# The attention mask added on TensorE, ranks kept in SBUF for the slot pass, slot numbers brought by ScalarE, and the expert table's store waited for beside the slot pass

**Profile.** One profiled execution on the slowest core, in us unless ns is written; L12 is line 12 of the kernel. 1 busy time (PEld: TensorE's weight loads), 2 busy tenths in 40 slices (PEclk: granted clock), 3 DMA queues, 4 the chain that ended last, 5 costly groups with the idle time before them and its releaser, 6 DMA issues. The chain is left out here.

```text
span 3750.4 us, 64048 instructions
## 1 busy us (share of the span) xinstructions
PE 2475.8 (66%) x21034; PEld 1190.2 (32%) x21034; DVE 2978.3 (79%) x4334; ACT 2500.3 (67%) x1684; POOL 2345.8 (63%) x1620
## 2 busy tenths in 40 slices
PE   4661556666766767667888885566666666666666
PEld 2441112222222222235767662122222222222224
DVE  5886899999898999941433336999999999999991
ACT  1110788888888888862333335878888788777883
POOL 1220888687787878752434446776767777767771
PEclk9896888888888888876999998878787778777875
DMA  7884122222222222225888883123222222222222
GB/s 249 307 305 144 62 70 82 69 83 81 101 85 77 76 81 84 99 66 157 249 241 244 243 243 106 53 73 97 75 79 81 69 83 77 74 75 81 79 68 87
DMA packets 376226, 445.79 MB, mean 119 GB/s; under 512 B 49186, under 2 KB 291698, under 8 KB 376051
## 3 DMA queue, kind: packets, MB, share of 16 engines
q1 hardware_dynamic: 293106, 283.77, 24.1%
q0 software_dynamic: 58752, 148.46, 12.0%
q10 hardware_dynamic: 24192, 11.02, 1.1%
HBM read 239.08 MB, written 204.02 MB: 118 GB/s over the span
## 5 line engine op out<-in xcount | busy, mean ns | idle before, releaser
L1082 DVE SCALAR_TENSOR_TENSOR u_dve<-s_win,rpos,ps_here 128x512 f32<-128x512 f32 x1792 | 1197.5, 740 | 119.6 <-PE ps_l L1174 84.4
L1174 PE MATMUL ps_l<-u_dve,wsel 128*32 128x512 f32 x6144 | 955.9, 751 | 425.4 <-ACT u_dve L991 187.0
L942 POOL TENSOR_TENSOR u_pool<-s_win 128x4096 f32<-128x4096 f32 x128 | 1022.3, 7987 | 7.7 <-DMA s_win<-s_dram 5.2
L993 ACT ACTIVATE u_dve<-u_dve 128x4096 f32<-128x4096 f32 x224 | 809.9, 3616 | 54.5 <-DVE u_dve L1082 54.5
L1077 DVE TENSOR_TENSOR u_dve<-s_win,ps_here 128x4096 f32<-128x4096 f32 x160 | 703.4, 4412 | 35.9 <-PE ps_l L1174 35.8
L930 POOL DMA_INDIRECT yg<-yslot_dram,slot_now x512 | 487.0, 951 | 284.5 <-issue 147.9
L921 POOL DMA_INDIRECT xslot_dram<-xr,slot_now x512 | 498.6, 974 | 147.0 <-issue 143.6
L991 ACT ACTIVATE u_pool<-u_pool,bdmg_sb 128x4096 f32<-128x4096 f32 x128 | 474.4, 3706 | 64.1 <-POOL u_pool L942 64.1
L991 ACT ACTIVATE u_dve<-u_dve,bdmg_sb 128x4096 f32<-128x4096 f32 x128 | 474.4, 3706 | 23.9 <-DVE u_dve L1077 22.2
L1174 PEld LDWEIGHTS ps_l<-u_dve,wsel 128*32 128x32 f32 x6144 | 190.4, 126 | 858.6 <-issue 545.9
L1013 ACT ACTIVATE at_sb<-ps_u 128x512 f32<-128x512 f32 x256 | 151.2, 591 | 362.5 <-PE ps_u L1230 291.4
(11 more groups left out here) (143 smaller groups left out, 3049.3 us busy)
## 6 DMA issues: line engine op xcount, KB each, us to landing
band<-band_dram SPq DMA_DIRECT2D x32, 2048.0 KB, 7.9
xslot_dram<-zero SPq DMA_DIRECT2D x16, 2688.0 KB, 10.0
xs<-xslot_dram SPq DMA_DIRECT2D x168, 256.0 KB, 3.7
yslot_dram<-ys POOLq DMA_DIRECT2D x168, 256.0 KB, 3.3
band_dram<-ml SPq DMA_DIRECT2D x64, 512.0 KB, 5.2
we<-in_w_expert SPq DMA_DIRECT2D x336, 64.0 KB, 2.8
s_win<-s_dram SPq DMA_DIRECT2D x64, 288.0 KB, 5.8
s_dram<-s_sb POOLq DMA_DIRECT2D x16, 1024.0 KB, 4.7
```

Source lines behind the costliest of these rows:

```text
L942: pool.tensor_tensor(item_buffer(n), windows(par, ty, d0, 8), s_win[:, par, ty, PAD:PAD + TC].unsqueeze(1).to_broadcast([P, 8, TC]), ALU.s ...
L993: act.activation(u, u, ACT.Gelu).then_inc(gelu_done, 1)
L1082: last = dve.scalar_tensor_tensor(out=item_buffer(n)[:, d, :], in0=s_win[:, par, ty, d0 + d + 1:d0 + d + 1 + TC], scalar=rpos[:, d0 + d:d0 ...
L1174: last = pe.matmul(ps_l[32 * g:32 * g + 32, cgrp % 2, ty, :], wsel[:, ty, q, :], item_buffer(n)[:, d, :], start=(q == 0), stop=(q == 3))
```

**Timings so far.**

| what | value |
|---|---|
| time, median of 3 runs | 3749.31 us (3739.18 to 3751.91) |
| the profiled execution | 3751.92 us, span 3750.4 us |
| busy share of the span | DVE 79%, ACT 67%, PE 66%, POOL 63% |
| first attention stage, 380 to 1000 us | DVE 569.01 us busy of 620, ACT 521.99, POOL 502.79, PE 399.59; granted clock 0.84 |
| experts, 1700 to 2310 us | PE 487.15 us busy of 610, DVE 236.02, ACT 217.64 |
| second attention stage, 3000 to 3600 us | DVE 564.69 us busy of 600, ACT 485.04, POOL 431.69, PE 390.29; granted clock 0.79 |
| an fp32 128x128 by 128x512 matmul (line 1157), 800 to 1600 us | mean 617 ns, x40 |
| four MAX8 over 128x160 in the slot pass | 1.01 us |

**Reference program.**

```python
# x: (8, 1024, 128) f32; 16 heads, horizon 64, 160 experts, top 8
def _L0_attn_ref(x, ...):
    strain = disp_win - disp[:, :, :, None, :]          # 64 windows per token
    bond_act = gelu(strain @ W_strain + rel_emb @ W_pos)
    bond_logits = (bond_act @ W_bond)[..., 0]
    damage = sigmoid((gelu(strain @ W_dmg + b_dmg) @ W_dmg_out)[..., 0] + b_dmg_out[0])
    logits = bond_logits - 10.0 * damage
    logits = jnp.where(cmask[None, None], logits, -jnp.inf)      # the mask
    weights = softmax(logits, axis=-1)
    out = einsum('bntd,bntde->bnte', weights, val_win)
    return out.transpose(0, 2, 1, 3).reshape(B, T, C) @ W_cproj

def _L0_ffn_ref(x, ...):
    probs = sigmoid(x @ router_w.T + expert_bias)
    top_w, top_idx = top_k(probs, 8)
    top_w = top_w / (sum(top_w) + 1e-09) * 2.5
    routed = sum over the chosen experts of top_w * down_e(silu(gate_e(x)))
    return routed + silu(x @ w_gate_shared.T) @ w_down_shared.T

xn = layernorm(x)
return x + _L0_attn_ref(xn, ...) + _L0_ffn_ref(xn, ...)
```

**Patch.** The first block's mask is added in PSUM: TensorE multiplies the identity by the mask, broadcast over the heads, with start=True, and then the four transposes of the first block are written as matmuls against the identity that accumulate on it. VectorE's addition and its copy in SBUF go; the maximum and the subtraction read PSUM. The ranks of all chunks stay in one SBUF tile; their store, the loads and two of the slot pass's buffers go, and its loop is unrolled, with the eight largest written straight to `slots_all` (now f32). The copy of a step's 32 slot numbers to `slot_now` moves from VectorE's item 0 to ScalarE's item 13 of the step before. SyncE's wait for the expert table's store moves from the block of the placement into that of the slot pass.

```diff
@@ slot pass
-                            dve.wait_ge(ranks_in[u], 16 * k + 16)
...
-                            dve.tensor_tensor(rk[:, u], rk[:, u], carry[:].unsqueeze(1).to_broadcast([P, J, NE]),
-                                              ALU.add).then_inc(slot_step, 1)
...
-                                dve.max(slotf[:, u, j * TOPK:(j + 1) * TOPK], rk[:, u, j, :]).then_inc(slot_step, 1)
-                            dve.wait_ge(slot_step, (1 + J) * (it + 1))
-                            dve.tensor_copy(slots_all[:, bass.ds(it * NS, NS)], slotf[:, u]).then_inc(slots_ready, 1)
+                    def move(it):
+                        ranks = ranks_all[:, it * J:(it + 1) * J, :]
+                        dve.tensor_tensor(ranks, ranks, carry[:].unsqueeze(1).to_broadcast([P, J, NE]), ALU.add)\
+                            .then_inc(slot_moved, 1)
+
+                    move(0)
+                    for it in range(NCH):
+                        if it + 1 < NCH:
+                            move(it + 1)
+                        dve.wait_ge(slot_moved, it + 1)
+                        for j in range(it * J, (it + 1) * J):
+                            last = dve.max(slots_all[:, j * TOPK:(j + 1) * TOPK], ranks_all[:, j, :])
+                        last.then_inc(slot_sorted, 1)
@@ router pass, GpSimd
-                        pool.tensor_tensor(rank_sb[:], rank_sb[:], unchosen[:], ALU.add).then_inc(rank_masked, 1)
-                        pool.wait_ge(rank_masked, it + 1)
-                        pool.dma_start(chunk_rows(rank_dram, it), rank_sb[:]).then_inc(stored["rank"], 16)
+                        ranks = ranks_all[:, bass.ds(it * J, J), :]
+                        pool.tensor_tensor(ranks, ranks, unchosen[:], ALU.add).then_inc(rank_masked, 1)
@@ placement and slot pass, SyncE
-                    sp.wait_ge(te_stored, 16)          # in the placement's block
+                    sp.wait_ge(te_stored, 16)          # in the slot pass's block
@@ attention, ScalarE (the same function on VectorE goes)
+                    def bring(s, it, par):
+
+                        if half == 0:
+                            if some(16 * NS * it):
+                                act.wait_ge(scattered[par], 16 * NS * it)
+                                act.sem_inc(held, 1)
+                        else:
+                            if some(NS * (s - first - 1)):
+                                act.wait_ge(sum_round, NS * (s - first - 1))
+                                act.sem_inc(held, 1)
+                        act.activation(slot_now[:, par], slots_all[:, bass.ds((s - first) * NS, NS)], ACT.Copy)\
+                            .then_inc(slots_here, 1)
...
+                            if n == 13 and "i" in st and (not isinstance(s, int) or s + 1 < end):
+                                bring(s + 1, it + par, 1 - par)
...
-                                act.wait_ge(centred, s)
@@ attention, VectorE
-                            if "i" in st and n == 0:
-                                bring(s, it, par)
...
-                                if j == 0:
...
-                                    dve.tensor_tensor(ml[:, 0], logit,
-                                                      mask_t[:].unsqueeze(2).to_broadcast([P, D, HH]), ALU.add)\
-                                        .then_inc(tokens_in, 1)
-                                    dve.wait_ge(tokens_in, 4 * (s - 1) + 1)
-                                    logit = ml[:, 0]
                                 dve.tensor_reduce(mx[:, j, :], logit.rearrange("p d h -> p h d"), AX.X, ALU.max)\
                                     .then_inc(max_in, 1)
+                                if j == 0 and some(32 * (s - 1)):
+                                    dve.wait_ge(band_out, 32 * (s - 1))
                                 dve.wait_ge(max_in, 4 * (s - 1) + j + 1)
                                 dve.tensor_tensor(ml[:, j], logit, mx[:, j, :].unsqueeze(1).to_broadcast([P, D, HH]),
-                                                  ALU.subtract).then_inc(tokens_in if j else centred, 1)
+                                                  ALU.subtract).then_inc(tokens_in, 1)
@@ attention, TensorE
+                                if j == 0:
+                                    pe.wait_ge(mask_loaded, 16 * ((it if par else it - 1) + 1))
+                                    pe.matmul(ps_u[:].rearrange("p (d h) -> p d h", h=HH), ident[:],
+                                              mask_t[:].unsqueeze(2).to_broadcast([P, D, HH]), start=True, stop=False)
                                 for g in range(CH):
...
+                                    if j == 0:
+                                        last = pe.matmul(logit, tokens, ident[:], start=False, stop=(g == CH - 1))
+                                    else:
+                                        last = pe.transpose(logit, tokens, ident[:])
```

More of the change, by code:

```diff
@@ L77, in moe_attention_layer @@
         xn_dram = dram("xn_dram", (NTOK, C))
-        rank_dram = dram("rank_dram", (NTOK, NE))
         part_dram = dram("part_dram", (NTOK, C))
@@ L115, in moe_attention_layer @@
         gates_all = sb("gates_all", [P, NBLK * TOPK])
-        slots_all = sb("slots_all", [P, NBLK * TOPK], U32)
+        slots_all = sb("slots_all", [P, NBLK * TOPK])
         w1 = sb("w1", [P, 2 * HG, P])
@@ L136, in moe_attention_layer @@
         slots_zeroed = sem("slots_zeroed")
+        routing = ctx.enter_context(ExitStack())
+        ranks_all = sb("ranks_all", [P, NCH * J, NE], F32, routing)
         with ExitStack() as c:
@@ L265, in moe_attention_layer @@
             ginv = sb("ginv", [P, J], F32, c)
-            rank_sb = sb("rank_sb", [P, J, NE], F32, c)
             unchosen = sb("unchosen", [P, J, NE], F32, c)
@@ L288, in moe_attention_layer @@
             rank_done, rank_ready, carry_used = sem("rank_done"), sem("rank_ready"), sem("carry_used")
-            stored = {n: sem(f"stored_{n}") for n in ("xn", "s", "v", "part", "rank")}
+            stored = {n: sem(f"stored_{n}") for n in ("xn", "s", "v", "part")}
             STEPS = 3 * J + 10
@@ L510, in body @@
                             dve.wait_ge(rank_done, it + 1)
-                            if some(16 * it):
-                                dve.wait_ge(stored["rank"], 16 * it)
-                            dve.tensor_tensor(rank_sb[:].rearrange("p (a b) e -> p a b e", a=2),
+                            dve.tensor_tensor(ranks_all[:, bass.ds(it * J, J), :].rearrange("p (a b) e -> p a b e", a=2),
                                               ps_r[:, :, 0:2 * NE].rearrange("p a (b e) -> p a b e", b=2),
@@ L610, in _ @@
                         .then_inc(te_stored, 16)
-                    sp.wait_ge(te_stored, 16)
         NS = J * TOPK
         with ExitStack() as c:
[L616 to L619, removed]
+            slot_moved, slot_sorted = sem("slot_moved"), sem("slot_sorted")
             with nc.Block() as block:
@@ L622, in _ @@
                 def _(sp):
[L623 to L629, removed]
+                    sp.wait_ge(te_stored, 16)
                 @block.vector
@@ L632, in _ @@
                 def _(dve):
-                    def body(k):
-                        for u in range(2):
-                            it = 2 * k + u
-                            dve.wait_ge(ranks_in[u], 16 * k + 16)
-                            if some(2 * (k - 1) + u + 1 if some(k) else 0):
-                                dve.wait_ge(slots_ready, 2 * (k - 1) + u + 1 if some(k) else 0)
-                            dve.tensor_tensor(rk[:, u], rk[:, u], carry[:].unsqueeze(1).to_broadcast([P, J, NE]),
-                                              ALU.add).then_inc(slot_step, 1)
-                            dve.wait_ge(slot_step, (1 + J) * it + 1)
-                            dve.sem_inc(held, 1)
-                            for j in range(J):
-                                dve.max(slotf[:, u, j * TOPK:(j + 1) * TOPK], rk[:, u, j, :]).then_inc(slot_step, 1)
-                            dve.wait_ge(slot_step, (1 + J) * (it + 1))
-                            dve.tensor_copy(slots_all[:, bass.ds(it * NS, NS)], slotf[:, u]).then_inc(slots_ready, 1)
@@ L648, in _ @@
-                    peeled(dve, NCH // 2, body)
-                    dve.wait_ge(slots_ready, NCH)
+                    def move(it):
[10 more added lines that the diff above has]
+                        last.then_inc(slot_sorted, 1)
@@ L652, in moe_attention_layer @@
+                    dve.wait_ge(slot_sorted, NCH)
+        routing.close()
         NI = 16
@@ L657, in moe_attention_layer @@
         tanh_done, logits_in = sem("tanh_done"), sem("logits_in")
-        turned, tokens_in, max_in, centred, exped = sem("turned"), sem("tokens_in"), sem("max_in"), sem("centred"), sem("exped")
+        turned, tokens_in, max_in, exped = sem("turned"), sem("tokens_in"), sem("max_in"), sem("exped")
```

(19 more changed lines are left out.)

**Outcome.** Faster: a run takes 1.1% less time than it did.

| | median us | ratio to before, 95% interval |
|---|---|---|
| before | 3750.61 (3739.18 to 3755.40, 4 runs) | |
| after | 3707.86 (3705.02 to 3714.19, 4 runs) | 0.9887 [0.9869, 0.9905] |

Faster by 1.1%, 43 us, where 3636 us were forecast, in a range of 3600 to 3675 us. The profiled execution has a span of 3706.8 us.

What follows compares the result with a forecast made beforehand. VectorE was taken to set the pace in both attention stages, though not alone. From 3749 us, 87 us in the attention and 26 us in the slot pass came off, giving 3636 us, range 3600 to 3675.

Steps and rivals of the forecast that it cites:

- 26 us: Slot pass: without the 13.64 us wait, 29 us of work left, ending near 353 instead of 379.5 us; 26 us saved.
- 134 x 0.65 = 87 us: Attention steps: 134 us taken from VectorE by copy and mask, less 35% given back, saves 87 us.
- 87 us of slot copy: VectorE in the attention steps: the slot copy's 68.0 + 19.0 us in 32 steps goes; about 0.3 us each on ScalarE.
- 47 us of mask: VectorE in the attention steps: addition gone, maximum and subtraction about 0.68 us from PSUM; 1.5 us a step, 47 in all.
- 35%: Attention: share of the 134 us taken as given back, with TensorE's added work, ScalarE and buffers closer to the limit.
- 1 to 1.5 us counted: TensorE ahead of VectorE's maximum: one 0.62 us matmul and four slower matmuls for transposes add 1 to 1.5 us a step.
- The strongest way to slower: Attention: TensorE's fp32 work and ScalarE's item 13 wait cost 4 us a step beyond VectorE's gain; near 3765 us; slower 0.02.

**Why the prediction was right in direction and wrong in size.**

**The main cause of the 43 us.** The way to the attention became 32.4 us shorter (383.0 to 350.6 us): ranks that stay in SBUF, and a store that nobody waits for. With these parts alone, mask and slot copy left on VectorE, the kernel took 3716.9 us, a ratio of 0.9920 where the whole change has 0.9887. The prediction had 26 us here: the wait of 13.64 us gone, and 29 us for the 16 additions and sets of maxima that stay. The mechanism held: the wait is 0.54 us. The size was 6 us low, because VectorE stopped at 319.8 and not 321.9 us, the unrolled chunks ran at 1.64 us where 1.83 were counted, and 321.9 + 29 is 351 where the prediction wrote 353.

**The step that failed: "134 x 0.65 = 87 us".** The prediction counted 134 us of VectorE's busy time in the attention as removed, 87 us of slot copy and 47 us of mask, took it for work that sets the pace, and guessed without a measurement that 35% would be given back. VectorE's busy time did fall, by 117 us, but the attention gave 10 to 14 us of time, so about nine tenths were given back. With only the slot copy put back on VectorE the kernel took 3703.5 us, no slower than with the copy on ScalarE; with only the mask put back it took 3717.0 us, and with both put back 3716.9 us. So the copy's 87 us were worth 0 and the mask's 47 us about 9 to 13 us.

**The copy.** The prediction saw that it waits inside for GpSimd (168 to 5161 ns for 32 columns) and still priced it in full. A copy that starts at 918.37 us ends at 923.52, when GpSimd's subtraction ends (923.47), so that time is a wait and not work. Beside it TensorE computes `ps_here`, 1.98 us, which VectorE needs next; without the copy VectorE waits for that instead (23.0 us in all before, 98.7 after). What is left over goes into the next wait for an item buffer: in an even step VectorE resumes 26.01 us after `ps_here` starts, with the copy and without it. The question not asked was what VectorE would wait for in the place of the copy.

**The mask.** The sizes on VectorE were right: the maximum 0.68 and the subtraction 0.69 us from PSUM, 47 us less in all. On TensorE the matmul was taken at 0.62 us, which is one of its two records, and takes 1.2 us; with the four matmuls in place of transposes TensorE got 1.4 us more work a step, inside the 1 to 1.5 us counted. The mask was worth time in the first half only, where the four traces with it on TensorE take 1093.0 to 1101.7 us for 15 steps and the four with it on VectorE 1106.5 to 1109.2. In one odd step there VectorE reached item 12 2.1 us earlier and the step took 77.4 instead of 79.5 us. In the even step that was aligned, VectorE was ahead by 1.7 us at the last block, and TensorE's transposes behind that block were only 0.3 us earlier: TensorE began the last block's transposes 1.9 us earlier and lost 1.6 us again on them and on the 16 matmuls between, which took 3.31 instead of 1.92 us at a granted clock of 0.57 instead of 1.00. In the second half the sum of the experts' rows is held behind GpSimd's subtraction and ends 4.09 us after it in both kernels. The sum's 16 accumulations need 4.28 us and took 9.70 in a step before and 9.62 in one after; all 512 took 201.3 us before and 219.0 after. The saved microsecond became a longer hold, and 15 steps took 1216.3 us, where they had taken 1216.7.

**That this hold lay in the step's chain was shown by moving it.** With the second half of the sum of the experts' rows put behind the last block of logits, the same instructions took 3653.8 us, 54 us less than the change, with ScalarE's idle ahead of its band copy down from 13.35 to 4.13 us. But the hold still pins VectorE there: in that order, undoing both attention edits cost 17.5 us, 7 of them in the second half, and not the 35 to 50 us that VectorE's saved time would make.

**The strongest way to slower did not happen, but a part of it is real.** The prediction's rival was that TensorE's added work and ScalarE's new wait lengthen every step by some 4 us more than VectorE gives back, ending near 3765 us; 4 us in each of 32 steps would in fact end near 3749 - 26 + 128 = 3851 us. With the mask back on VectorE and TensorE relieved the kernel was slower, not faster, so TensorE's work did not outweigh the saving. But it was not free either: TensorE's 16 matmuls ahead of those transposes took 5 us more in twelve steps of the first half; in the six even ones of these their granted clock was 0.50 to 0.61, where it had been 1.00 in five. ScalarE's copy takes 0.22 us a step, and moving it back changed nothing.

**Still open.** In the even steps 6 to 12 of the first half TensorE stands idle 3.1 to 4.7 us (in step 10, 4.00 before and 3.86 after) ahead of its first item, with nothing in the trace that it waits for, and VectorE's 6.5 us of waiting (6.62 before) end only with the item behind it, which takes 3.64 us. No run took this apart. Nor does one show why TensorE was granted the lower clock in the even steps once the mask was its own: the added matmuls, and idle times that fell otherwise, came together. The split of the 32 us is from traces; by time the store's wait is 6 to 9 us with overlapping intervals. Single traces of the same first half differed by 9 us (1093.0 to 1101.7), so the mask's gain is read from the medians and from all eight traces together.

**What to carry to other kernels.**

Before a saving on the busiest engine is counted, look whether the instruction's time is work: a spread of 0.17 to 5.16 us for one shape, with ends that fall on the end of another engine's instruction, is a hold, and removing the instruction does not remove what the engine then waits for. In a loop where engines follow each other item by item, follow the engine to its next two waits and ask whether they end later than the saving; here they did for the copy everywhere, and for the mask all through the second half. An operation that another engine can hold belongs behind the result that others wait for: that order alone gave 54 us, more than the whole change.

**What the runs showed of the hardware.**

A `scalar_tensor_tensor` with one SBUF input and one from PSUM was never stretched by GpSimd: its 1792 instances took 729 to 750 ns in both kernels, while the 128x128 form with both inputs in SBUF, 0.33 us when free, took up to 8.07 us in the kernel after, behind a GpSimd subtraction that reads SBUF. The Trainium skill states this ("SBUF — State Buffer", section "Who interferes with whom"): a VectorE instruction with at most one SBUF input, outside the two-port modes, does not contend, one with two contends with GpSimd's reads. The trace agrees in both points. What was new is how exact the release is: a held group of 16 accumulations, 4.28 us long when free, ends 4.09 or 4.10 us after GpSimd's subtraction in nearly every case in all eight traces, with only its first accumulation long, and a held copy of 128x32 ends 0.05 us after it.
